# A decoder layer with mixture-of-experts work on one Trainium2 core: two routed epochs become three, with a gap, and gathers move into the attention slots

## The chip, the cores and the metric

The kernel runs on one core of a Trainium2 chip. The metric is device time in microseconds, from the first to the last instruction of one execution. The kernel before was timed three times: 1183.29, 1188.66 and 1189.15 us, median 1188.66 us.

## The reference, cut to what matters

Sixteen steps (the first axis of x), each of 256 tokens with 256 features, all in float32. Three sublayers, each followed by a layer norm:

```python
x = layernorm(x + time_mix(x))            # k, v, r projections; a decaying sum over steps; W_out
x = layernorm(x + cross_attention(x, ctx))  # 16 heads of 16, softmax over 256 context rows
# mixture of experts, 16 experts of width 128, 4 chosen per token, plus a shared one
weights, idx = gate(x, w_gate)
combine = (one_hot(idx, E) * weights[..., None]).sum(1)
g = silu(einsum('th,efh->tef', x, w1_e)); u = einsum('th,efh->tef', x, w3_e)
routed = einsum('tef,ehf,te->th', g * u, w2_e, combine)
x = layernorm(x + routed + swiglu(x, w1_s, w3_s, w2_s))
```

The decaying sum makes step s of the time mix depend on step s-1. The experts' work of a step depends on that step alone.

## The kernel before, in words

Five engines run programs written out by hand, tied by semaphores. The order of the work is a table of *slots*: each of the 16 steps has 8 slots, and in slot (s, g) every engine does its share for pair of heads g of step s (scores, clip and maximum, exponentials, transposes, values), and beside it pieces of the steps s+2 and s+1 (time mix, projections) and of the step s-1 (output projection, router, shared expert). Slots are numbered u = 8 (s + 2) + g, so (0, 0) is 16 and the first unit behind the last slot is TAIL = 144. On VectorE the two instructions that mark a slot are the clip of a pair of heads (L1255, reads bS) and the maximum (L1257); the clip in slot (s, g) is that of the pair two slots later, so a stretch between "clip 8k" and "clip 8k + 8" runs from slot (k-1, 6) to slot (k, 5).

*Routing.* A token's four copies are scattered by an indirect DMA into rows that are sorted by expert (`Xs`); GpSimd's `send(s - 2, part)` issues them in four parts of two in step s (L1656). The rows of an expert are worked on in blocks of 128; because each expert's last block is only partly filled, an *epoch* of n steps has 8n + 16 blocks, or 4n + 8 *pairs* of blocks. An epoch needs a *plan* once its last step is routed: VectorE counts and numbers the blocks (`plan`), TensorE turns the columns (`turn_plan`), VectorE writes the tables (`tables`) and finds each token's row in the result (`locate`, in parts of four steps each). The experts' blocks that are not full must hold finite numbers. For epoch 0 SyncE's `pad` writes 16 blocks behind the rows after the plan; for a later epoch `fill` writes the whole of `Xs` ahead of time.

*A pair.* SyncE fetches two blocks (`fetch`, L468); TensorE transposes them (`turn_rows`, L774), multiplies by the expert's two up weights (`gate_up`, L792), transposes the hidden rows (`turn_hidden`, L815) and multiplies down (`down`, L835); ScalarE takes the tanh and copies, VectorE makes the hidden rows (`hidden`, L1366, L1375); SyncE puts the result into `Ys`. In a slot, one pair runs in this way beside the attention work. In the tail, a *unit* is one pair, or one of 16 units that apply an expert densely to the last step, which isn't routed.

*Where it stands.* START = slot (11, 6) = 110. Epoch 0 has 9 steps and 44 pairs, epoch 1 has 6 steps and 32 pairs: 76 pairs and 16 dense units, 92 units in a row from u = 110. 34 pairs lie in slots, 58 units in the tail. Its first ten units stand beside the rest of step 15.

*Back to tokens.* For each half step (128 tokens) of the 15 routed steps GpSimd issues four indirect DMAs (`gather`, L1680), VectorE adds the four rows with their weights to the stored sum (`combine`, L1499), takes the moments of a whole step, and a later `finish` normalises; SyncE stores. All 30 halves stand in the tail, one per 1.7 units. GpSimd has them behind all its step work; gather 0 waits until every pair of epoch 0 is written, gather 18 (the first of epoch 1) for every pair of epoch 1.

Of the kernel before, what the change touches and what calls it, by code (L numbers as in the profile page):

```python
# [76 lines left out]
EPOCHS = [Epoch(0, 0, 9, 0), Epoch(1, 9, 6, 44)]  # L77
# [13 lines left out]
START = slot_of(11, 6)  # L91
TAIL = slot_of(L, 0)
AHEAD, LATE, BASES, XBUFS = 4, 3, 5, 3
# [7 lines left out]
LAST_LOCATE = {TAIL + 7: 0, TAIL + 8: 1}  # L101
FIRST = TAIL - START
# [11 lines left out]
def decoder_layer(nc, x, xT, ctxT, vecs, rows, wproj, wctx, wo, w1, w3, w2, wg, ident, sel, sel2, picks, below, out):  # L114
# [4 lines left out]
    with ExitStack() as ctx:  # L119
# [153 lines left out]
        s_fill = sem("s_fill")  # L273
# [128 lines left out]
        def _(sp):  # L402
# [50 lines left out]
            def fetch(i):  # L453
                e = PAIR_EPOCH[i]
                if i == e.pair:
# [4 lines left out]
                    if e.k:  # L460
                        sp.wait_ge(s_fill, 16 * E)
# [24 lines left out]
            def slot(s, g):  # L486
                a, b, t, u = s + 1, s + 2, s - 1, slot_of(s, g)
                i = u - START
                if s in PLANS and g == 1:
# [9 lines left out]
                if 0 <= i - 2 < ROUTED:  # L499
                    put(i - 2)  # L500
                if i == -2:
                    for k in range(XBUFS):
                        fetch(k)
                if 0 <= i < ROUTED:
                    fetch(i + XBUFS)
                if 0 <= t < L and g == 7:
                    sp.wait_ge(d_acc.sem, d_acc.at(t))
                    sp.dma_start(Base[t], stg[:, :, :]).then_inc(s_base, 16)

            def tail(u):  # L510
                i = u - START
# [29 lines left out]
        def _(pe):  # L541
# [218 lines left out]
            def turn_rows(i):  # L760
# [8 lines left out]
                if 2 <= i <= FIRST:  # L769
                    pe.wait_ge(a_y.sem, a_y.at(i - 2))  # L770
# [29 lines left out]
            def turn_hidden(i):  # L800
# [8 lines left out]
                else:  # L809
                    if i:  # L810
                        pe.wait_ge(a_y.sem, a_y.at(i - 1))
                    if i + 1 < ROUTED:
# [7 lines left out]
            def down(i, w):  # L820
                pe.wait_ge(a_h.sem, a_h.at(i))
                w2f = W2[:, :, :].rearrange("p c d -> p (c d)")
                if i == ROUTED:
                    pe.wait_ge(d_cols.sem, d_cols.at(1))
                    pe.wait_ge(d_rows.sem, d_rows.at(1))
# [22 lines left out]
            def slot(s, g):  # L848
                n, a, b, t = 8 * s + g, s + 1, s + 2, s - 1
                i = slot_of(s, g) - START  # L850
# [23 lines left out]
                if 0 <= i - 1 < ROUTED:  # L874
                    turn_hidden(i - 1)
                if 0 <= i < ROUTED:
                    if i == 0:
                        load_weights(0, 0)
                        load_weights(0, 1)
                    gate_up(i, weights[i])  # L880
                    load_weights(i + 1, 0)
                if 0 <= i - 1 < ROUTED:
                    down(i - 1, weights.pop(i - 1))
                if 0 <= i < ROUTED:
# [26 lines left out]
                if 0 <= i + 1 < ROUTED:  # L911
                    turn_rows(i + 1)

            def tail(u):
                i = u - START
# [31 lines left out]
        def _(act):  # L947
# [142 lines left out]
            def slot(s, g):  # L1090
                n, a, b, t = 8 * s + g, s + 1, s + 2, s - 1
                i = slot_of(s, g) - START
                heads, A, B, T = 0 <= n < PAIRS, 0 <= a < L, 0 <= b < L, 0 <= t < L
                if 0 <= i < ROUTED:
# [11 lines left out]
                if 0 <= i - 1 < ROUTED:  # L1106
                    copy_hidden(i - 1)
                if 0 <= n + 1 < PAIRS:
                    exps(n + 1, 0)
                if 0 <= i < ROUTED:  # L1110
                    tanh_gate(i)
                if 0 <= i - 1 < ROUTED:
                    copy_y(i - 1)
# [20 lines left out]
            def tail(u):  # L1134
                i = u - START
# [26 lines left out]
        def _(dve):  # L1162
# [349 lines left out]
            def slot(s, g):  # L1512
                n, a, b, t, u = 8 * s + g, s + 1, s + 2, s - 1, slot_of(s, g)
                i = u - START
# [37 lines left out]
                if 0 <= i < ROUTED:  # L1552
                    hidden(i)
                if T and g == 5:
# [7 lines left out]
            def tail(u):  # L1562
                i = u - START
# [39 lines left out]
        def _(pool):  # L1603
# [42 lines left out]
            def send(s, part):  # L1646
# [3 lines left out]
                if s == EPOCHS[1].first and part == 0:  # L1650
# [110 lines left out]
```

## Time and profile before

| | before |
|---|---|
| timed runs | 1183.29, 1188.66, 1189.15 us |
| the profiled execution's own time | 1170.67 us |
| its span | 1168.8 us |
| TensorE, VectorE, ScalarE, GpSimd busy | 1051.5, 845.3, 651.4, 573.5 us |
| granted TensorE clock, mean | 0.962 of 2.4 GHz |

The span is what the rows below count in: their times start at its first instruction. The profiled execution was 18 us (1.5%) shorter than the median of the timed runs, so a number read from it is a part of 1170.67 us, and a difference worked out from it is added to the median.

### The profile page before, as it was taken

The page shows a single profiled execution, that of the slowest core. Times are in us where ns is not written, and L with a number is a line of the kernel's source. Part 1 is how long each engine was busy: PE and PEld are TensorE (multiplying, and loading weights), DVE is VectorE, ACT ScalarE, POOL GpSimd, SP SyncE. Part 2 cuts the span into 40 slices and gives each one's busy share as a digit, 9 for nine tenths or more (in the row PEclk, how much of TensorE's full clock was granted, in tenths as well). Part 3 has the DMA queues.
Part 4 walks back from the last instruction along what each step waited for, and adds up shares of the span by engine and source line. Part 5 has one row for each costly group of instructions (what it writes and reads, how often), then busy time and mean ns, then how long its engine had stood idle before and what let it go on. Part 6 is the DMA issues. An engine that isn't in the chain of part 4 may idle for free.

```text
span 1168.8 us, 21336 instructions
## 1 busy us (share of the span) xinstructions
PE 1051.5 (90%) x6580; PEld 808.0 (69%) x6580; DVE 845.3 (72%) x1706; ACT 651.4 (56%) x1924; POOL 573.5 (49%) x567
## 2 busy tenths in 40 slices
PE   4688999999999999999887999999999999999780
PEld 2466767767677676776665877877777778787670
DVE  2466798898898988989895756656566362667676
ACT  0257666666666566665564666666767434444220
POOL 5543547548465474563645253251202022777475
PEclk8879999999999999999898999999999999999995
DMA  9604224153251431112102223222223355888444
GB/s 261 191 2 142 84 86 145 54 168 111 95 169 53 144 104 37 53 53 85 59 27 80 81 79 108 84 81 77 91 87 100 95 176 168 248 267 268 149 143 131
DMA packets 110525, 135.47 MB, mean 116 GB/s; under 512 B 10176, under 2 KB 98128, under 8 KB 110416
## 3 DMA queue, kind: packets, MB, share of 16 engines
q1 hardware_dynamic: 98896, 102.63, 27.7%
q0 software_dynamic: 11520, 31.47, 8.6%
q8 instruction: 58, 0.95, 0.3%
q14 instruction: 51, 0.42, 0.1%
HBM read 60.66 MB, written 73.40 MB: 115 GB/s over the span
## 4 chain that ended last, share of the span: by engine, by line
PE 58%; DVE 21%; POOL 6%; issue 6%; ACT 5%; DMA 2%; SPq 2%; DVEq 0%; ACTq 0%; POOLq 0%
PE bS L735 8%; PE bT L562 8%; PE bM L548 6%; PE bY L792 6%; POOL yg L1680 4%; DVE Sc L1255 4%; PE bO L756 4%; DVE nmx L1257 3%; PE bU L665 3%; PE bC L835 3%; PE bU L692 2%; PE bM L555 2%; PE bM L596 2%; ACT Sc L1011 2%; PE bU L555 2%
## 5 line engine op out<-in xcount | busy, mean ns | idle before, releaser
L1011 ACT ACTIVATE Sc<-Sc,nmx 128x256 f32<-128x256 f32 x512 | 252.9, 500 | 0.0
L1255 DVE TENSOR_SCALAR Sc<-bS 128x1024 f32<-128x1024 f32 x128 | 155.1, 1212 | 128.6 <-PE bS L735 128.5
L1019 ACT ACTIVATE PT<-bT 128x512 f32<-128x512 f32 x256 | 151.4, 591 | 165.1 <-PE bT L562 164.1
L562 PE MATMUL bT<-idn,Sc 128*128 128x128 f32 x1024 | 167.2, 287 | 10.2 <-ACT PT L1019 9.6
L562 PEld LDWEIGHTS bT<-idn,Sc 128*128 128x128 f32 x1024 | 114.6, 143 | 84.6 <-issue 54.9
L1656 POOL DMA_INDIRECT Xs<-x,slots x120 | 118.8, 990 | 104.7 <-DVE slots L1349 76.4
L1606 POOL TENSOR_TENSOR rstd<-vpe,mhalf 128x2 f32<-128x2 f32 x48 | 34.7, 725 | 268.1 <-DVE vpe L1180 267.6
L1680 POOL DMA_INDIRECT yg<-Ys,yslots x120 | 118.3, 986 | 86.0 <-DMA Ys<-PT 51.5
L1257 DVE TENSOR_REDUCE nmx<-Sc 128x4 f32<-128x1024 f32 x128 | 156.2, 1220 | 4.4
L735 PE MATMUL bS<-KT,QT 32*128 32x256 f32 x1024 | 149.0, 409 | 3.0 <-DVE Sc L1255 3.0
L735 PEld LDWEIGHTS bS<-KT,QT 32*128 32x128 f32 x1024 | 89.4, 188 | 40.3 <-issue 30.9
L548 PE MATMUL bM<-mix,Wp 128*128 128x256 f32 x384 | 99.9, 406 | 17.7 <-POOL mix L1625 8.1
L792 PE MATMUL bY<-W,xbT 128*128 x440 | 105.1, 382 | 3.2 <-DVE Sc L1375 1.8
L1011 ACT ACTIVATION_READ_ACCUMULATOR Sc<-Sc,nmx 128x1 f32 x512 | 99.0, 193 | 0.0
L548 PEld LDWEIGHTS bM<-mix,Wp 128*128 128x128 f32 x384 | 73.9, 202 | 32.3 <-issue 15.7
L792 PEld LDWEIGHTS bY<-W,xbT 128*128 128x128 f32 x440 | 80.3, 190 | 15.2 <-issue 5.8
L1499 DVE SCALAR_TENSOR_TENSOR acc<-yg,wtok,acc 128x256 f32<-128x256 f32 x120 | 58.3, 486 | 18.0 <-DMA yg<-Ys,yslots 14.7
L756 PE MATMUL bO<-PT,Vs 128*32 128x256 f32 x1024 | 70.6, 395 | 0.1
L1366 DVE SCALAR_TENSOR_TENSOR tgb<-tgb,bY 128x256 f32<-128x256 f32 x63 | 26.1, 415 | 57.9 <-ACT tgb L1064 57.8
L1055 ACT ACTIVATE xbT<-bC 128x512 f32<-128x512 f32 x55 | 32.8, 597 | 56.0 <-PE bS L833 31.5
L1625 POOL TENSOR_TENSOR mix<-mix,xTs 128x512 f32<-128x512 f32 x48 | 62.0, 1291 | 3.8
L665 PE MATMUL bU<-ao,W 128*128 128x256 f32 x256 | 60.7, 380 | 0.8 <-DVE stg L1357 0.8
(211 smaller groups left out, 1992.3 us busy)
## 6 DMA issues: line engine op xcount, KB each, us to landing
Xs<-Wo SPq DMA_DIRECT2D x16, 1664.0 KB, 8.3
xb<-Xs SPq DMA_DIRECT2D x152, 128.0 KB, 2.1
Ys<-PT SPq DMA_DIRECT2D x43, 256.0 KB, 3.3
Ys<-yb SPq DMA_DIRECT2D x33, 256.0 KB, 2.4
W<-w SPq DMA_DIRECT2D x4, 1152.0 KB, 11.1
xTs<-xT SPq DMA_DIRECT2D x16, 256.0 KB, 2.9
x<-x SPq DMA_DIRECT2D x16, 256.0 KB, 4.0
Base<-stg SPq DMA_DIRECT2D x15, 256.0 KB, 2.1
```

Of the source, the lines that this page charges most:

```text
L548: last = mm(dst[:, m, :], w[:, j, m * P:(m + 1) * P], src[:, j, :], start=(j == 0), stop=(j == n - 1))
L562: last = pe.transpose(dst[:, j, t * P:(t + 1) * P], src[:, t, j * P:(j + 1) * P], idn[:, :])
L665: last = mm(N[:, w, :], W13[:, j, c, w, :], x2T[:, j, :], start=(j == 0), stop=(j == ND - 1))
L735: last = mm(cut[:, m, t, :], QT[r:r + HB, s % 2, odd, j, t * P:(t + 1) * P], KT[r:r + HB, s % 2, j, :], start=True, stop=True)
L756: last = mm(cols(bO)[HB * c:HB * (c + 1), i, :], v, PT[:, (QUAD * q + c) % RING, k, :], start=(m == 0 and k == 0), stop=(m == 1 and k == N ...
L792: last = mm(cols(gu_bank(i))[:, b, :], xbT[:, i % 2, j, b, :], wj[:, bass.ds(w[b], 2 * F)], start=(j == 0), stop=(j == ND - 1))
L1011: last = fn(Sc[:, n % 3, m, t, :], Sc[:, n % 3, m, t, :], ACT.Exp, bias=nmx[:, n % 3, m, t:t + 1], accum_out=rs[:, s % 2, t, h:h + 1])
L1019: fn(flat(PT[:, h % RING]), bT[:, :], ACT.Copy).then_inc(a_pt.sem, 1)
L1255: ts(Sc[:, n % 3].rearrange("p m t k -> p (m t k)"), flat(bS[:, :, :]), CLAMP, -CLAMP, ALU.min, ALU.max).then_inc(d_clip.sem, 1)
L1257: dve.tensor_reduce(flat(nmx[:, n % 3]), Sc[:, n % 3].rearrange("p m t k -> p (m t) k"), AX.X, ALU.max, negate=True).then_inc(d_max.sem, 1)
L1656: pool.indirect_dma_start(Xs[EPOCH_OF[s].k], bass.IndirectOffsetOnAxis(ap=slots[:, s % 2, q:q + 1], axis=0), x2[:, s % 2, q // TOPK, :], N ...
L1680: pool.indirect_dma_start(yg[:, j % AHEAD, k, :], None, Ys[e.k], bass.IndirectOffsetOnAxis(ap=yslots[:, l, q:q + 1], axis=0)).then_inc(s_y ...
```

## The change

Epochs of 7, 5 and 3 steps take the place of epochs of 9 and 6. With 16 blocks more for the third epoch there are 84 pairs rather than 76, and 100 units. The first 36 pairs start in slot (8, 6), the step in which epoch 0 is planned, and end in (13, 1). The slots (13, 2) to (13, 5) have no pair; in them epoch 1 is planned. From (13, 6) on a pair stands in every slot again, 18 of them, and the rest follows in the tail. So 54 pairs lie in slots (34 before) and 46 units in the tail (58 before). Epoch 2 is planned in the tail, where epoch 1 was. GpSimd's program of the steps 13 to 16 is written out: gather 0 stands in step 13, gathers 1 to 8 in every second slot of the steps 14 and 15, the other 21 one per 2 1/3 units in the tail, and `pace` holds each of them, and most of the sends there, until VectorE has made the hidden rows of the slot before (`d_t2`). A half step is combined three slots after its gather. The stored sums of the steps 0 to 4 are loaded from slot (12, 1) on. `fill` runs for epoch 1 in the steps 0 to 5 (16 times 1408 KB; before 16 times 1664 KB in the steps 0 to 7) and for epoch 2 in the steps 9 to 12 (16 times 896 KB).

```diff
-EPOCHS = [Epoch(0, 0, 9, 0), Epoch(1, 9, 6, 44)]
+EPOCHS = [Epoch(0, 0, 7, 0), Epoch(1, 7, 5, 36), Epoch(2, 12, 3, 64)]
+LAST = EPOCHS[-1]
...
-START = slot_of(11, 6)
+START, AGAIN = slot_of(8, 6), slot_of(13, 6)
+FRESH = [0, EPOCHS[1].pair]
+BEGIN = AGAIN - EPOCHS[1].pair
...
+def unit(u):
+
+    if u < START + EPOCHS[0].pairs:
+        return u - START if u >= START else None
+    return u - BEGIN if u >= AGAIN else None
...
-COMBINED = [START + EPOCHS[0].pairs + 7 + 17 * j // 10 for j in range(NT * DENSE)]
+GATHERED = [slot_of(13, 5)] + [slot_of(14, 1) + 2 * j for j in range(8)] + [TAIL + 7 + 7 * j // 3 for j in range(NT * DENSE - 9)]
+COMBINED = [u + 3 for u in GATHERED]
...
-BASE_AT = {TAIL + 6 + l: l for l in range(BASES)}
+BASE_AT = {slot_of(12, 1) + l: l for l in range(BASES)}
...
-SUMMED = START + UNITS + 4
+SUMMED = BEGIN + UNITS + 4
...
@@ SyncE, slot
-                if 0 <= s < E // 2 and g in (1, 6):
-                    fill(2 * s + g // 6)
+                if 0 <= s < 6 and g in (0, 2, 6) and 3 * s + g // 2 - g // 6 < E:
+                    fill(EPOCHS[1], 3 * s + g // 2 - g // 6)
+                if 9 <= s < 13 and g in (0, 2, 3, 6):
+                    fill(EPOCHS[2], 4 * (s - 9) + (0, 2, 3, 6).index(g))
...
-                if i == -2:
+                if unit(u + 2) in FRESH:
                     for k in range(XBUFS):
-                        fetch(k)
+                        fetch(unit(u + 2) + k)
...
@@ TensorE, turn_rows
-                if 2 <= i <= FIRST:
+                if i in FRESH and i:
+                    pe.wait_ge(a_y.sem, a_y.at(i - 1))
+                elif 2 <= i <= FIRST:
                     pe.wait_ge(a_y.sem, a_y.at(i - 2))
...
@@ VectorE, slot
-                if 0 <= i < ROUTED:
+                if i is not None:
                     hidden(i)
+                if u in HALF_AT:
+                    combine(HALF_AT[u])
...
@@ GpSimd
+            def pace(u):
+
+                i = unit(u - 1)
+                if i is not None and i < UNITS:
+                    pool.wait_ge(d_t2.sem, d_t2.at(i))
+
             def gather(j):
...
+                pace(GATHERED[j])
                 if j >= AHEAD:
                     pool.wait_ge(d_sum.sem, d_sum.at(j - AHEAD))
...
                 send(s - 2, 3)
+                if s == 13:
+                    gather(0)
                 if B:
                     sums(b)
+
+            def step_14():
+                send(12, 0)
+                gather(1)
+                rsqrt(1, 13)
+                rsqrt(0, 15)
+                pace(slot_of(14, 2))
+                send(12, 1)
+                add_bo(15)
+                gather(2)
+                pace(slot_of(14, 4))
+                send(12, 2)
+                gather(3)
+                pace(slot_of(14, 6))
+                send(12, 3)
+                gather(4)
...
-            for s in range(-2, L + 1):
+            for s in range(-2, 14):
                 step(s)
-            for j in range(NT * DENSE):
+            step_14()
+            step_15()
+            step_16()
+            for j in range(9, NT * DENSE):
                 gather(j)
```

`step_15` and `step_16` go on in the manner of `step_14`, with the sends of the steps 13 and 14 and the gathers 5 to 8 (none in step 16).

The order of the instructions shows this at two places. The first is TensorE behind the plan of epoch 0. Before, in the steps 10 and 11 (the slots (10, 5) and (10, 6)), only attention and projections follow (bS scores, bT turned probabilities, bM and bU projections):

```order
L665 MATMUL bU<-ao,W 128x256 x4
L548 MATMUL bM<-mix,Wp 128x256 x4
L735 MATMUL bS<-KT,QT 128x256 x4
L562 MATMUL bT<-idn,Sc 128x128 x4
L548 MATMUL bM<-mix,Wp 128x256 x4
L756 MATMUL bO<-PT,Vs 32x256 x8
L562 MATMUL bT<-idn,Sc 128x128 x4
```

Now the same place is in step 8, and the first pair's rows stand in it (L794 is `turn_rows`, L812 `gate_up`, L866 the loads of the weights' places):

```order
L683 MATMUL bU<-ao,W 128x256 x4
L566 MATMUL bM<-mix,Wp 128x256 x4
L794 MATMUL bC<-idn,xb 128x128 x4
L753 MATMUL bS<-KT,QT 128x256 x4
L580 MATMUL bT<-idn,Sc 128x128 x4
L566 MATMUL bM<-mix,Wp 128x256 x4
L866 TENSOR_LOAD w_of
L866 ISA x2
L866 TENSOR_LOAD w_of
L866 ISA x2
L812 ISA
L812 MATMUL bY<-W,xbT 128x256
```

The transposes of the fetched rows moved to the end of slot (8, 5), the very step of the plan; before they stood at the end of slot (11, 5), a step and more behind it. The same piece stands a second time in slot (13, 5).

The second place is GpSimd's program from step 14 on. Before, sends, then 24 gathers in one piece (six half steps), with nothing but their own waits between them (rstd is a reciprocal root, x1b the biased rows):

```order
L1606 TENSOR_TENSOR rstd<-vpe,mhalf 128x2
L1666 TENSOR_TENSOR x1b<-x,bo_row 128x256 x2
L1656 DMA Xs<-x,slots 26752x256 x6
L1606 TENSOR_TENSOR rstd<-vpe,mhalf 128x2
L1656 DMA Xs<-x,slots 26752x256 x8
L1606 TENSOR_TENSOR rstd<-vpe,mhalf 128x2
L1656 DMA Xs<-x,slots 26752x256 x6
L1680 DMA yg<-Ys,yslots 128x256 x24
```

Now, in the steps 14 and 15:

```order
L1681 DMA Xs<-x,slots 14464x256 x2
L1691 TENSOR_TENSOR x1b<-x,bo_row 128x256 x2
L1712 DMA yg<-Ys,yslots 128x256 x4
L1681 DMA Xs<-x,slots 14464x256 x2
L1712 DMA yg<-Ys,yslots 128x256 x4
L1681 DMA Xs<-x,slots 14464x256 x2
L1712 DMA yg<-Ys,yslots 128x256 x4
L1681 DMA Xs<-x,slots 14464x256 x2
L1712 DMA yg<-Ys,yslots 128x256 x4
L1631 TENSOR_TENSOR rstd<-vpe,mhalf 128x2 x2
L1681 DMA Xs<-x,slots 14464x256 x2
L1712 DMA yg<-Ys,yslots 128x256 x4
```

Sends and gathers (L1712) alternate, four DMAs to a half step, and the roots that the next norms need stand behind a gather.

## Rows read from the trace of the kernel before

**Rows 1.** The page, part 1: busy us (share) xinstructions of each engine

```profile
PE 1051.5 (90%) x6580; PEld 808.0 (69%) x6580; DVE 845.3 (72%) x1706; ACT 651.4 (56%) x1924; POOL 573.5 (49%) x567
```

**Rows 2.** Stretches of the run: start:end length, busy by engine, clock, DMA

```profile
471.50:519.20 47.70, 45.37 (x313) 33.43 (x314) 43.03 (x76) 31.59 (x100) 28.15 (x28) 1.00 0.14 44
519.20:577.30 58.10, 52.03 (x325) 38.10 (x325) 53.29 (x109) 32.76 (x102) 31.27 (x29) 0.91 0.26 89
577.30:633.40 56.10, 45.91 (x306) 33.00 (x305) 43.02 (x76) 31.39 (x99) 28.12 (x27) 0.93 0.14 45
633.40:705.10 71.70, 71.28 (x451) 56.61 (x452) 46.15 (x92) 45.49 (x129) 27.98 (x27) 0.98 0.28 88
705.10:776.40 71.30, 70.88 (x457) 56.52 (x458) 44.94 (x92) 46.59 (x131) 28.04 (x27) 1.00 0.27 86
776.40:845.90 69.50, 69.08 (x449) 54.94 (x449) 44.85 (x92) 46.09 (x130) 19.84 (x20) 1.00 0.26 81
845.90:899.00 53.10, 52.95 (x363) 41.36 (x364) 31.37 (x65) 37.06 (x107) 8.46 (x9) 1.00 0.29 95
899.00:970.40 71.40, 66.44 (x390) 56.02 (x391) 36.41 (x133) 32.28 (x83) 8.47 (x9) 1.00 0.43 130
970.40:1135.80 165.40, 151.79 (x778) 127.55 (x776) 108.50 (x290) 63.13 (x160) 109.32 (x114) 0.99 0.70 211
1135.80:1168.80 33.00, 4.72 (x14) 3.55 (x14) 20.29 (x58) 0.38 (x1) 20.74 (x23) 0.58 0.44 136
```

**Rows 3.** Groups by line, 776.4 to 845.9: xcount | busy us, mean ns | idle

```profile
L1255 DVE TENSOR_SCALAR Sc<-bS 128x1024 f32<-128x1024 f32 x9 | 11.0, 1224 | 14.0 <-PE bS L735 14.0
...
L792 PE MATMUL bY<-W,xbT 128*128 x64 | 15.1, 379 | 0.0
...
L835 PE MATMUL bC<-W,hTb 128*128 x32 | 8.3, 381 | 0.4 <-ACT hTb L1075 0.4
...
L774 PE MATMUL bC<-idn,xb 128*128 128x128 f32 x32 | 4.9, 274 | 0.0
```

**Rows 4.** Time line of VectorE, step 10: start us, us, line, what

```profile
537.81 0.16 DVE L1416 TENSOR_SCALAR bcnt<-bM 128x16 f32<-128x16 f32 x1
...
541.93 1.21 DVE L1255 TENSOR_SCALAR Sc<-bS 128x1024 f32<-128x1024 f32 x1
...
561.26 1.22 DVE L1255 TENSOR_SCALAR Sc<-bS 128x1024 f32<-128x1024 f32 x1 [1.62 <-PE bS L735]
...
563.66 1.52 DVE L1476 TENSOR_TENSOR stg<-eids,numb 128x512 f32<-128x512 f32 x1
...
573.37 1.22 DVE L1255 TENSOR_SCALAR Sc<-bS 128x1024 f32<-128x1024 f32 x1
```

**Rows 5.** Time line of GpSimd, step 10

```profile
573.80 0.96 POOL L1656 DMA_INDIRECT Xs<-x,slots  x1 [0.30 <-issue]
```

**Rows 6.** One line: the sends, and their way to landing

```profile
L1656 POOL DMA_INDIRECT Xs<-x,slots x120: 954/962/1205, 151.8 to 943.9; - x120
...
DMA to landing us min/median/max: 2.4/2.5/6.3
```

**Rows 7.** Time line of SyncE, step 11

```profile
626.52 5.88 SPq L468 DMA_DIRECT2D xb<-Xs  x6
```

**Rows 8.** Time line of TensorE, step 11

```profile
630.18 1.11 PE L774 MATMUL bC<-idn,xb 128*128 128x128 f32 x4 [6.34 <-DMA xb<-Xs]
```

**Rows 9.** Time line of VectorE, dense units and what follows them

```profile
1100.49 0.48 DVE L1499 SCALAR_TENSOR_TENSOR acc<-yg,wtok,acc 128x256 f32<-128x256 f32 x1 [5.17 <-DMA yg<-Ys,yslots]
...
1155.04 2.04 DVE L1499 SCALAR_TENSOR_TENSOR acc<-yg,wtok,acc 128x256 f32<-128x256 f32 x4 [1.90 <-DMA yg<-Ys,yslots]
...
1160.50 1.00 DVE L1499 SCALAR_TENSOR_TENSOR acc<-yg,wtok,acc 128x256 f32<-128x256 f32 x2 [0.72 <-DMA yg<-Ys,yslots]
```

**Rows 10.** One line: the gathers, xcount and duration

```profile
L1680 POOL DMA_INDIRECT yg<-Ys,yslots x120: 942/957/1200, 984.3 to 1157.2; - x120
```

**Rows 11.** Who TensorE waited for, 970.4 to 1135.8: us, times, longest

```profile
PE bT L795 <- DVE Sc L1381: 5.6, 2, 4.5
```

More of the change, by code:

```diff
@@ L498, in slot @@
                     load_rows(b)
-                if 0 <= i - 2 < ROUTED:
-                    put(i - 2)
-                if i == -2:
+                if done is not None:
+                    put(done)
+                if unit(u + 2) in FRESH:
                     for k in range(XBUFS):
-                        fetch(k)
-                if 0 <= i < ROUTED:
+                        fetch(unit(u + 2) + k)
+                if i is not None and not any(f <= i + XBUFS < f + XBUFS for f in FRESH):
                     fetch(i + XBUFS)
@@ L873, in slot @@
                     first_part(b, 2)
[L874 to L879, printed above, removed]
[L880 to L884 removed]
+                if prior is not None:
+                    turn_hidden(prior)
+                if i is not None:
+                    if i in FRESH:
+                        load_weights(i, 0)
+                        load_weights(i, 1)
+                    gate_up(i, weights[i])
+                    if i + 1 not in FRESH:
+                        load_weights(i + 1, 0)
+                if prior is not None:
+                    down(prior, weights.pop(prior))
+                if i is not None and i + 1 not in FRESH:
                     load_weights(i + 1, 1)
@@ L1649, in send @@
                     return
-                if s == EPOCHS[1].first and part == 0:
-                    pool.wait_ge(s_fill, 16 * E)
+                if s and s == EPOCH_OF[s].first and part == 0:
+                    pool.wait_ge(s_fill[EPOCH_OF[s].k], 16 * E)
                 if part == 0:
@@ L1698, in step, with step_15, step_16 @@
                 send(s - 2, 3)
+                if s == 13:
+                    gather(0)
                 if B:
                     sums(b)
+            def step_14():
[13 more added lines that the diff above has]
+                gather(4)
+            def step_15():
+                pace(slot_of(15, 0))
+                send(13, 0)
+                gather(5)
+                rsqrt(1, 14)
+                pace(slot_of(15, 2))
+                send(13, 1)
+                gather(6)
+                pace(slot_of(15, 4))
+                send(13, 2)
+                gather(7)
+                pace(slot_of(15, 6))
+                send(13, 3)
+                gather(8)
+            def step_16():
+                pace(TAIL)
+                send(14, 0)
+                pace(TAIL + 1)
+                send(14, 1)
+                rsqrt(1, 15)
+                pace(TAIL + 3)
+                send(14, 2)
+                pace(TAIL + 4)
+                send(14, 3)
             pool.iota(numb[:, :], [[1, 2 * E]], base=0, channel_multiplier=0, allow_small_or_imprecise_dtypes=True).then_inc(s_numb, 1)
```

71 lines of the change are left out of this document (38 added, 33 removed).

## The prediction

> **What bounds the kernel now.** I read the page's first part, then cut the span into stretches at the clips that mark eight slots, and only then the time lines at the edges of the stretches. The page says that TensorE is busy 1051.5 of 1168.8 us [rows 1]. The stretches say where that differs [rows 2]. Eight slots without pairs take 47.7 us (471.5 to 519.2); eight with pairs 71.3 us (705.1 to 776.4), with TensorE busy 70.9. So a pair in a slot costs (71.3 - 47.7) / 8 = 2.95 us. In the stretch with pairs VectorE waits 14.0 us for the scores ahead of nine clips, and TensorE waits for nearly nothing [rows 3]: TensorE is the bound. In the tail behind the first ten units (970.4, the hidden rows of pair 34 + 10 = 44, to 1135.8, those of unit 91) 47 units take 165.4 us, 3.52 us each, with TensorE busy 151.8, 3.23 each. Behind the last unit come 33.0 us with TensorE nearly idle [rows 2], while half steps are combined 5.46 us apart (1155.04, 1160.50), each after a wait for its gather [rows 9]: there GpSimd sets the pace, with four gathers of 0.96 us [rows 10] and what lies between them.
>
> The two stretches with neither full pace are the plan (519.2 to 577.3, 58.1 us) and the start of the pairs (577.3 to 633.4, 56.1 us): 18.8 us above two times 47.7. Their clock is 0.91 and 0.93, and 0.98 just after [rows 2].
>
> **The sum, part by part, against the profiled span of 1168.8 us.**
>
> *More pairs in slots.* The steps 9, 10, 11 are in full pairs as well as 12, and half of 8 and 13 are re-made. I lay out the clips from 423.8 (47.7 before 471.5, a step like the one shown) to 899.0. Before: 47.7, 47.7, 58.1, 56.1, 71.7, 71.3, 69.5, 53.1 = 475.2.
>
> *Step 8, plan and start in one step.* Of the plan's 10.4 us (58.1 - 47.7) the chain from 537.81 to 541.93 is 4.1, and from `locate` on (563.66 to 573.37) 9.7 lie between two clips, of which some is caught up [rows 4]. Now the fetch of pair 0 follows in that same step, and it must wait for the sends of step 6. In step 10 of before the last of these was issued at 573.80 [rows 5]; it lands 2.5 us later, 576.3 [rows 6]. From SyncE's first fetch (626.52) to TensorE's transposes (630.18) it took 3.66 [rows 7, 8], so these would start at 580.0, and the next clip 3.2 later as before (630.18 to 633.4), 583.2. Without plan and start it would have stood at 519.2 + 47.7 = 566.9. So plan and start together cost 16.3, less than the 18.8 of before, because the wait for the rows overlaps `locate`. Step 8: 64.0. The 16 pads on SyncE are issued well before. Behind the waiting fetch on SyncE stand only the rows x of step 10, needed a step later, and the first fills.
>
> *Steps 9 to 12.* 71.7 + 3 x 71.3 = 285.6. *Step 13*: four slots with pairs, four without, (47.7 + 71.3) / 2 = 59.5; the last pair's hidden and down part 1.4 (its share by L835 is 8.3 / 8 = 1.0, and two transposes); plan and start again 16.3, less 2.1 for `locate` over 5 rather than 7 steps: 75.1. *Step 14* 69.5 + 0.4 for the start (71.7 - 71.3), *step 15* 53.1 as before. Together 64.0 + 285.6 + 75.1 + 69.9 + 53.1 = 547.7, that is 72.5 us more than before.
>
> *Combines in slots.* Seven halves move onto VectorE in the steps 14 and 15, 2.04 us each [rows 9] and moments for every second. VectorE is busy 44.9 of 69.5 us there and waits for TensorE [rows 2, 3], so most of it is hidden; in slots 6 the router fills VectorE too. Bounds: 0, and all of it, 7 x 2.04 + 3 x 1.2 = 18. I take 4, near the lower end, since the rows show TensorE as the bound, and 1 for the two halves at the start of the tail.
>
> *Gathers in slots.* Nine half steps at four times 1.26 us (0.96 and 0.30 issue) are 5.1 us, two slots apart, 17.8 us: GpSimd has the room, busy 19.8 of 69.5 [rows 2]. Behind each paced gather wait a send and the root for the next norm; gather 1 and 5 wait for the hidden rows of slot g = 0 and end in slot 1, and the moments come in slot 2. Gather 0 stands before `sums(15)`, which waits for slot (13, 6) anyhow. I cost this at nothing; if the cover is gone, it is 5 us once, in step 13.
>
> *Fills.* 16 x 896 KB more traffic beside pairs. DMA share there is 0.27 [rows 2] and the fetches run three slots ahead, some 25 us. Nothing; bound above, 2.
>
> *Tail.* From unit 64, which stands at u = 154 as unit 44 did before, to unit 99 are 35 intervals rather than 47. Full price 3.52 gives 123.2; the floor is TensorE's 3.23, 113.1. Some of the difference was a stall: a combine waits 5.17 us for its gather [rows 9], and TensorE then 5.6 for dense hidden rows [rows 11], which comes from gather 18 being held back until all of epoch 1 is written. Gather 24, held in the same way now, stands at unit 96, eight units behind the last put. So I take 118: 47.4 less.
>
> *Behind the last unit.* Before 33.0 us. Now gather 26 is held until unit 99's hidden rows exist, and 27, 28 and 29 follow it on GpSimd: 4 x 5.46 = 21.8, then landing, combine, moments, root, norm and store, which took 1168.8 - 1160.5 = 8.3 and 1 to 2 of landing before it: 31 to 32 us. I take 32, 1 less. Nothing is won where the tail has its largest idle time: this is the main reason for the forecast.
>
> Sum: 72.5 + 4 + 1 - 47.4 - 1 = +29.1 us. In words: 20 more pairs in slots at 2.95 are 59 dearer, 12 fewer units in the tail save 47, and a second plan and start with its half-empty slots costs the rest. The eight additional pairs are 8 x 3.5 = 28 us of TensorE work by L792, L835 and L774 [rows 3], about the whole difference. The profiled execution would be 1170.67 + 29.1 = 1199.8. The timed median of before was 18 us above its profiled execution; I add the difference to the median: 1188.66 + 29.1 = 1217.8, say 1218.
>
> **A rule on the shared port.** The sends, issued among VectorE's full load, take 954 to 1205 ns, median 962 [rows 6]; the gathers of the tail 942 to 1200, median 957 [rows 10]. So no row shows an indirect DMA held up by VectorE. The Trainium skill ("SBUF — State Buffer", Who interferes with whom) has it that VectorE in a two-port mode locks GpSimd out of their shared port pair for a whole instruction, and with it the writing of descriptors for GpSimd's DMAs; by it gathers among the attention's instructions would be slower than in the tail. The rows above don't bear it out for the sends, which stand in the same slots. What it would do here is rival 4.
>
> **Rivals.**
> 1. *Stalls add up at the new places.* The combines are exposed (18 instead of 4), since clip, router and combine stand in one program and the scores wait for the clip. For it: slot 6 has the router's chain. Against: 14.0 us of waiting ahead of nine clips. 1218 + 14 = 1232. Chance 0.15.
> 2. *The last gathers are ready.* If GpSimd catches up, only the dense sum, moments, norm and store stand behind the last unit, some 11 us (8.3 and the sum) rather than 32: -21, and units at the floor, -5. 1218 - 26 = 1192, within 0.5%. Against it: `pace` ties gather 26 to unit 99. Chance 0.06.
> 3. *Pairs ride free in the attention slots* (the other side). If in the steps 8 to 13 VectorE sets the pace, a pair costs there only its own VectorE time, twice 0.41 us. For it: VectorE is busy 43.0 of 47.7 us in a step without pairs, nearly TensorE's 45.4 [rows 2]. 20 x (2.95 - 0.83) = 42.4 less: 1218 - 42 = 1176, faster. It decides once a pair in a slot costs less than 2.95 - 29.1 / 20 = 1.5 us. Against it: steps 12 and 13 of before already ran in this way, at 2.95. Chance 0.06.
> 4. *Gathers held up by VectorE.* Each of the four of a half step is held for one clip, 1.22 us [rows 4]: 4 x (1.26 + 1.22) = 9.9 us, still under 17.8 between two gathers, so only gather 0 would push `sums(15)`, by at most 5: 1223. Chance 0.03.
>
> **The numbers.** The forecast holds 0.70, its own range is 1208 to 1228. To the rivals' times is added that the timed runs stood 18 us from the profiled one, so the median can move by some of it. The range is 1199 to 1238: it takes in rival 1, rival 4 and most of the forecast with cheap tail units, and leaves the rivals 2 and 3 out. This kernel's measurement can tell 0.5% (6 us) from no change. Faster (below 1183): 0.06, rival 3. Within: 0.07, rival 2 and the edge of the forecast (0.01). Slower: 0.87, the rest.
>
> **What would show it.** In the profile after: clips eight slots apart by about 71 us in the steps 9 to 12 (right) or below 60 (rival 3). A wait of TensorE for xb ahead of the transposes at (8, 5), some 5 to 7 us, and again at (13, 5). The last clip (899.0 before) near 976. 35 units in about 118 us. From the last hidden rows to the end 30 to 33 us; 11 would be rival 2. TensorE busy about 1080 us. VectorE waiting less for the scores, and TensorE for the clip in the steps 14 and 15, would be rival 1. The prediction is wrong if a pair in a slot costs under 2.5 us or if the last 33 us shrink.

## The result, and the profile after

The changed kernel takes 1211.51 us (median of 10 timed runs, 1203.77 to 1217.65), the kernel before 1187.14 us (10 runs, 1173.03 to 1191.17). The ratio is 1.0232, with a 95% interval of 1.0184 to 1.0279: slower by 24 to 28 us. The forecast was 1218 us, 2.45% above the 1188.66 us that were known when it was made. The profiled execution took 1206.22 us with a span of 1204.4 us, 35.6 us more than that of before. The timed runs differ by less than the two profiled ones, which stand 16.5 us (before) and 5.3 us (after) below their medians.

The page's first part of the changed kernel (busy us, share of the span, count), to set beside [rows 1]:

```profile
PE 1084.3 (90%) x6724; PEld 836.7 (69%) x6724; DVE 846.0 (70%) x1741; ACT 669.0 (56%) x1956; POOL 573.8 (48%) x567
```

TensorE has 144 more products, 18 for each of the eight additional pairs, and is busy 33 us longer; VectorE and GpSimd are busy as long as before. In e1_tight, e3_nine_left_out and e7_seven_in_slots, whose mean clock was higher (0.958 to 0.965 instead of 0.951), the same products kept TensorE busy 26 to 27 us longer than before (1077.4 to 1078.4 us), so some 6 of the 33 us belong to the clock of this execution. The stretches of the changed kernel, cut at the same places as [rows 2] (the first is step 5, then from the clip of slot (7, 6) on; 1054.5 and 1167.0 are the hidden rows of the units 64 and 99):

```profile
282.00:334.70 52.70, 50.36 (x315) 36.78 (x314) 43.23 (x76) 31.70 (x100) 28.22 (x28) 0.90 0.28 95
430.00:494.10 64.10, 52.90 (x321) 38.12 (x322) 51.00 (x104) 32.62 (x101) 30.84 (x29) 0.86 0.27 87
494.10:565.10 71.00, 70.58 (x447) 56.01 (x448) 46.11 (x91) 45.48 (x129) 27.97 (x27) 0.98 0.41 128
565.10:636.80 71.70, 71.05 (x457) 56.47 (x458) 44.87 (x91) 46.48 (x131) 28.03 (x27) 1.00 0.43 140
636.80:708.20 71.40, 70.98 (x457) 56.42 (x458) 44.88 (x91) 46.48 (x131) 28.04 (x27) 1.00 0.44 139
708.20:779.70 71.50, 71.08 (x457) 56.54 (x458) 44.93 (x92) 46.47 (x131) 28.03 (x27) 1.00 0.47 149
779.70:853.40 73.70, 61.30 (x395) 47.05 (x395) 52.89 (x112) 40.15 (x117) 32.55 (x31) 0.94 0.26 85
853.40:923.70 70.30, 69.88 (x439) 55.31 (x440) 50.78 (x103) 45.11 (x128) 31.59 (x32) 0.97 0.32 100
923.70:976.80 53.10, 52.95 (x363) 41.36 (x363) 41.35 (x91) 37.07 (x107) 21.62 (x23) 1.00 0.42 126
976.80:1054.50 77.70, 70.56 (x405) 59.46 (x404) 45.13 (x159) 33.49 (x86) 24.99 (x27) 0.98 0.48 149
1054.50:1167.00 112.50, 106.93 (x548) 90.29 (x547) 73.05 (x198) 41.92 (x108) 65.40 (x68) 1.00 0.63 190
1167.00:1204.40 37.40, 3.41 (x16) 2.37 (x14) 20.25 (x58) 0.77 (x2) 19.82 (x22) 0.61 0.39 116
```

| | before | after, forecast | after |
|---|---|---|---|
| eight steps ahead of step 8 | 374.1 | 374.1 | 380.2 |
| step 8: plan and first start | 47.7 | 64.0 | 64.1 |
| steps 9 to 12 | 47.7, 58.1, 56.1, 71.7 (233.6) | 285.6 | 285.6 |
| step 13: plan and second start | 71.3 | 75.1 | 73.7 |
| steps 14, 15 | 69.5, 53.1 | 123.0 + 4 | 70.3, 53.1 |
| last clip to unit 64 (44) | 71.4 | 72.4 | 77.7 |
| to the last unit | 165.4 | 118 | 112.5 |
| behind the last unit | 33.0 | 32 | 37.4 |

### The profile page after: what moved, and what is told of

The parts are those of the page before. It is cut to its first block, busy times and chain, and to the rows that moved or that the text cites. A ratio compares the mean times of both kernels' runs of the same rounds, so it can differ in the third digit from the quotient of the medians.

```text
span 1204.4 us, 22014 instructions
## 1 busy us (share of the span) xinstructions
PE 1084.3 (90%) x6724; PEld 836.7 (69%) x6724; DVE 846.0 (70%) x1741; ACT 669.0 (56%) x1956; POOL 573.8 (48%) x567
## 4 chain that ended last, share of the span: by engine, by line
PE 65%; DVE 17%; issue 6%; POOL 5%; ACT 4%; DMA 2%; SPq 1%; DVEq 0%; ACTq 0%; POOLq 0%
PE bS L753 9%; PE bT L580 8%; PE bY L812 8%; PE bM L566 7%; PE bO L774 4%; PE bC L855 4%; PE bU L683 3%; DVE Sc L1278 3%; PE bC L794 2%; PE bM L614 2%; PE bU L710 2%; PE bM L573 2%; PE bU L573 2%; DVE nmx L1280 2%; POOL yg L1712 2%
## 5 line engine op out<-in xcount | busy, mean ns | idle before, releaser
L1712 POOL DMA_INDIRECT yg<-Ys,yslots x120 | 117.8, 982 | 103.5 <-DVE Sc L1398 41.6
L753 PE MATMUL bS<-KT,QT 32*128 32x256 f32 x1024 | 151.6, 415 | 1.7 <-DVE Sc L1278 1.7
L812 PE MATMUL bY<-W,xbT 128*128 x552 | 133.3, 385 | 5.0 <-DVE Sc L1398 4.7
L566 PE MATMUL bM<-mix,Wp 128*128 128x256 f32 x384 | 102.5, 414 | 16.9 <-POOL mix L1650 8.0
L812 PEld LDWEIGHTS bY<-W,xbT 128*128 128x128 f32 x552 | 101.7, 193 | 18.9 <-issue 6.8
L1389 DVE SCALAR_TENSOR_TENSOR tgb<-tgb,bY 128x256 f32<-128x256 f32 x77 | 31.8, 414 | 65.4 <-ACT tgb L1086 65.4
L1077 ACT ACTIVATE xbT<-bC 128x512 f32<-128x512 f32 x69 | 41.2, 597 | 62.6 <-PE bC L794 40.0
L1658 POOL TENSOR_TENSOR wkv<-wkv,eu 128x512 f32<-128x512 f32 x16 | 16.7, 1042 | 108.0 <-DVE wkv L1250 108.0
```

The source lines that it names most:

```text
L566: last = mm(dst[:, m, :], w[:, j, m * P:(m + 1) * P], src[:, j, :], start=(j == 0), stop=(j == n - 1))
L753: last = mm(cut[:, m, t, :], QT[r:r + HB, s % 2, odd, j, t * P:(t + 1) * P], KT[r:r + HB, s % 2, j, :], start=True, stop=True)
L812: last = mm(cols(gu_bank(i))[:, b, :], xbT[:, i % 2, j, b, :], wj[:, bass.ds(w[b], 2 * F)], start=(j == 0), stop=(j == ND - 1))
L1712: pool.indirect_dma_start(yg[:, j % AHEAD, k, :], None, Ys[e.k], bass.IndirectOffsetOnAxis(ap=yslots[:, l, q:q + 1], axis=0)).then_inc(s_y ...
```

## The experiments

The first four share a chip and the runs of the kernel before (median 1187.81 us), the last four another such set (1189.9 us). Ratios are to the kernel before in the same set, with their 95% intervals in brackets; "by ratios" means the difference of the run's ratio to the changed kernel's 1.0232. For e3 and e5 these intervals overlap the changed kernel's (1.0184 to 1.0279) widely, and for e2, e6 and e7 their ends still touch it, so with these five the stretches of the profile carry the argument more than the total.

**e1_tight.** The 21 gathers of the tail one per 2 units.

```diff
-... + [TAIL + 7 + 7 * j // 3 for j in range(NT * DENSE - 9)]
+... + [TAIL + 7 + 2 * j for j in range(NT * DENSE - 9)]
```

> The changed kernel with the 21 gathers of the tail one per 2 units rather than one per 2 1/3, so that the last is held until unit 98 or so and not issued as the fourth behind unit 99. Theory A (what stands behind the last unit is set by where the table puts the last gathers, not by GpSimd's speed): the stretch from the last hidden rows to the end falls from 37.4 us to about 37.4 - 3 x 5.5 = 21 us, the units before it stay near 3.2 us each; time 16 us below the changed kernel's, about 1195. Rival B (GpSimd or VectorE is at its limit in the tail, so that gathers put earlier only slow the units): the units grow to 3.5 us and more, the time stays within 4 us of the changed kernel's.

1196.4 us, ratio 1.0123 (1.0080 to 1.0165): 15 us less than the changed kernel by medians, 13 by ratios. Its stretches from the last clip, from unit 64, and behind unit 99:

```profile
972.30:1050.00 77.70, 70.53 (x403) 59.40 (x403) 45.34 (x160) 33.60 (x86) 24.92 (x27) 0.98 0.48 149
1050.00:1161.30 111.30, 106.18 (x544) 89.49 (x543) 78.70 (x214) 41.79 (x108) 73.83 (x78) 1.00 0.70 210
1161.30:1186.50 25.20, 4.10 (x20) 3.02 (x18) 14.12 (x42) 0.77 (x2) 10.24 (x12) 0.69 0.31 95
```

The last stretch fell by 12.2 us, from 37.4 to 25.2; 21 was expected. The units didn't grow: 111.3 us for 35 intervals, 3.18 each. Theory A holds, rival B falls: the table, not an engine at its limit, had put these gathers too late. It falls short of 21 because two half steps and not one are still gathered behind the last unit, eight DMAs from 1160.66 to 1170.50 at GpSimd's own pace.

**e2_tail_gathers.** All 30 halves in the tail, no `gather` in the steps 13 to 15.

```diff
-GATHERED = [slot_of(13, 5)] + [slot_of(14, 1) + 2 * j for j in range(8)] + [...]
+GATHERED = [TAIL + 7 + 17 * j // 10 for j in range(NT * DENSE)]
```

> The changed kernel with all 30 half steps gathered in the tail, one per 1.7 units, none in the slots. Theory A (gathers and combines in slots are hidden, and GpSimd needs 5.4 us per half): the steps 14 and 15 get about 1 us shorter, the start of the tail about 5; GpSimd then needs 30 x 5.4 = 162 us from about 1045, so that the end comes at about 1215 in the profile, 8 to 14 us later than with the changed kernel. Rival B (the nine halves in slots cost more than they bring): no more than the changed kernel's time, 1200 to 1211.

1222.45 us, ratio 1.0335 (1.0267 to 1.0403): 12 us more by ratios. Step 14, last clip to unit 64, the units, and what stands behind them:

```profile
857.80:927.30 69.50, 69.07 (x439) 54.78 (x440) 46.13 (x90) 45.16 (x128) 19.73 (x20) 0.98 0.25 81
980.50:1052.50 72.00, 67.60 (x397) 57.10 (x397) 36.03 (x133) 32.21 (x83) 22.05 (x23) 1.00 0.44 136
1052.50:1173.60 121.10, 108.78 (x555) 91.45 (x553) 89.44 (x242) 43.62 (x111) 85.06 (x89) 1.00 0.68 203
1173.60:1223.10 49.50, 4.71 (x14) 3.61 (x14) 28.72 (x79) 0.38 (x1) 33.53 (x36) 0.55 0.45 136
```

Behind the last unit are 49.5 us, with GpSimd busy 33.5. In exchange step 14 is 0.8 us shorter and the start of the tail 5.7. Theory A holds: gathers in slots bring more than they cost, in a kernel with three epochs. In step 13, which here has no gather, TensorE's wait at the second start is shorter than the changed kernel's 10.15 us (shown further down):

```profile
854.67 1.12 PE L794 MATMUL bC<-idn,xb 128*128 128x128 f32 x4 [8.92 <-DMA xb<-Xs]
```

**e3_nine_left_out.** Without the DMAs and sums of the nine halves.

```diff
-                for k in range(TOPK):
+                r = j - 9
+                for k in range(TOPK if r >= 0 else 0):
```

> The changed kernel without the four gathers and four sums of each of the nine halves that stand in slots or at the start of the tail (steps 0 to 3 and half of step 4 lack their routed part); their moments, roots and norms stay. Theory A: this work is hidden in the slots, and only the piece of 2.04 us in the unit in which epoch 2 is planned is not (TensorE waited 3.2 us there and its clock fell): 3 to 7 us less than the changed kernel, nearly all of it between the last clip and unit 64. Rival B (combines in slots are exposed, 2.04 us each): 14 to 18 us less, most of it in the steps 14 and 15.

1203.45 us, ratio 1.0185 (1.0119 to 1.0252): 6 us less by ratios. Step 14, and last clip to unit 64:

```profile
851.60:921.40 69.80, 69.37 (x439) 55.02 (x440) 47.28 (x95) 45.15 (x128) 19.51 (x20) 0.97 0.26 80
974.60:1048.80 74.20, 69.00 (x403) 58.33 (x403) 39.67 (x148) 33.51 (x86) 19.07 (x20) 1.00 0.46 144
```

The gain is 0.5 us in step 14, 1.3 in step 13 (72.4 instead of 73.7 us) and 3.5 at the start of the tail: theory A. The seven sums in slots are covered.

**e4_early_fetch.** The kernel *before*, with the first fetches ahead of the loads in SyncE's slot (11, 4).

```diff
+                if i == -2:
+                    for k in range(XBUFS):
+                        fetch(k)
                 if 0 <= a < L and 0 <= b < L and g == 4:
                     if s + 3 < L:
                         load_turned(s + 3)
                     load_context(b)
...
-                if i == -2:
-                    for k in range(XBUFS):
-                        fetch(k)
```

> The kernel before (two epochs, nothing in slots but pairs) with one edit on SyncE: in slot (11, 4) the three first fetches stand ahead of the loads for later steps, the first of which waits for GpSimd's mixes until 624.4. Theory A (the 6.3 us in which TensorE waited for xb there came from that order on SyncE, not from the sends): the wait goes, and the slower clock behind it, 6 to 9 us less than the kernel before, about 1180. Rival B (the wait is only replaced by one for the mixes, or VectorE is late in that slot anyhow): within 2 us of the kernel before.

1175.08 us, ratio 0.9903 (0.9849 to 0.9957): 11.5 us less than the kernel before by the ratio, 5 to 18 by its interval, and the fastest of all. TensorE at the end of slot (11, 5), to set beside [rows 8]:

```profile
629.30 1.99 PE L548 MATMUL bM<-mix,Wp 128*128 128x256 f32 x8
631.13 0.60 PE L774 MATMUL bC<-idn,xb 128*128 128x128 f32 x4
```

The wait of 6.34 us is gone and the transposes take 0.60 us instead of 1.11. The stretches that were 56.1 and 71.7 [rows 2]:

```profile
584.70:632.80 48.10, 44.26 (x306) 32.26 (x305) 43.03 (x75) 31.23 (x99) 26.96 (x26) 1.00 0.12 40
632.80:703.20 70.40, 69.97 (x451) 55.61 (x452) 45.01 (x92) 45.66 (x130) 29.24 (x29) 1.00 0.31 99
```

8.0 and 1.3 us less, 9.3 together. Theory A holds. The rows had been ready; a load that waits for GpSimd stood in front of them in one queue. The two profiled executions as wholes differ by only 1.1 us (1168.8 and 1167.7), since the steps 3 and 4, ahead of the edit, took 49.3 and 51.0 us in this one.

**e5_later_start.** First pair in slot (9, 0).

```diff
-START, AGAIN = slot_of(8, 6), slot_of(13, 6)
+START, AGAIN = slot_of(9, 0), slot_of(13, 6)
```

> The changed kernel with the first pair in slot (9, 0) rather than (8, 6); the number of pairs in slots stays 54, since the stretch without pairs ahead of the second start shrinks from four slots to two. Theory A (TensorE's 6.9 us wait for xb at (8, 5) comes from starting in the step in which the last sends of the epoch go out, and two slots later they have landed): the wait goes and the slower clock behind it, 6 to 9 us less than the changed kernel, about 1203. Rival B (the wait is covered by VectorE's lateness after the tables anyhow): within 2 us of the changed kernel.

1204.45 us, ratio 1.0169 (1.0089 to 1.0250): 7 us less, with wide intervals. The steps 8 and 9:

```profile
442.00:497.80 55.80, 51.89 (x325) 37.59 (x326) 51.94 (x104) 32.62 (x102) 30.84 (x29) 0.91 0.25 81
497.80:563.10 65.30, 62.86 (x408) 48.63 (x407) 44.88 (x87) 41.74 (x121) 28.05 (x27) 1.00 0.44 141
```

They take 121.1 instead of 135.1 us; two pairs moved out of them account for 5.9, the wait (now gone) and its slower clock for the other 8.1. Theory A. The second start gained too, which wasn't expected: step 13 holds two pairs more here, 5.9 us, but took only 1.0 us longer (74.7 instead of 73.7), and TensorE waited 5.72 us for xb instead of 10.15. By the stretches that is 13 us in all, by the ratio 7 to 8 with an interval that holds both.

**e6_later_again.** Second start in slot (14, 0).

```diff
-START, AGAIN = slot_of(8, 6), slot_of(13, 6)
+START, AGAIN = slot_of(8, 6), slot_of(14, 0)
```

> The changed kernel with the second start in slot (14, 0) rather than (13, 6): 52 pairs in slots and 48 units in the tail, everything in the tail's table unmoved. Theory A: TensorE's 10.2 us wait for xb at (13, 5) goes (-9); two pairs cost 3.2 in the tail instead of 2.95 in a slot (+0.5); the last gathers stand two units earlier against the last unit, so 5 us less lie behind it: together 12 to 15 us less than the changed kernel, about 1198. Rival B (the wait is covered): only the 5 of the last gathers, about 1206.

1196.67 us, ratio 1.0102 (1.0014 to 1.0191): 15 us less by both. The steps 13 and 14, and behind the last unit:

```profile
791.50:855.40 63.90, 60.70 (x399) 47.25 (x400) 52.88 (x112) 40.36 (x118) 28.72 (x27) 1.00 0.24 76
855.40:921.30 65.90, 62.37 (x400) 48.12 (x399) 50.78 (x100) 41.22 (x120) 35.47 (x36) 0.97 0.36 109
1171.70:1202.50 30.80, 3.03 (x14) 2.37 (x14) 17.13 (x49) 0.52 (x2) 15.51 (x17) 0.60 0.35 107
```

129.8 instead of 144.0 us for the two steps, of which 5.9 are the two pairs; 6.6 less at the end. Theory A. The profiled execution was the slowest of its four (1204.36 us; the fastest took 1186.31): its clip of slot (7, 6) already stands 10.4 us later than the changed kernel's, so its whole span, 1202.5 us, shows hardly any gain.

**e7_seven_in_slots.** Seven halves in slots, 23 in the tail.

```diff
-GATHERED = [slot_of(13, 5)] + [slot_of(14, 1) + 2 * j for j in range(8)] + [TAIL + 7 + 7 * j // 3 for j in range(NT * DENSE - 9)]
+GATHERED = [slot_of(13, 5)] + [slot_of(14, 1) + 2 * j for j in range(6)] + [TAIL + 7 + 7 * j // 4 for j in range(NT * DENSE - 7)]
```

> The changed kernel with seven halves gathered in slots rather than nine, and the other 23 in the tail one per 1 3/4 units, the last at unit 99. Theory A: the combine that stood in the unit in which epoch 2 is planned is gone from there, so that the stretch from the last clip to unit 64 falls from 77.7 to about 72 us; behind the last unit remain about 22 us instead of 37; units 3.3 instead of 3.2 (+3). 17 us less than the changed kernel, about 1194, a little below the one with one gather per 2 units. Rival B (GpSimd's 5.4 us per half against 1.75 units of 3.2 us is too tight, and the gathers fall behind): 30 us and more behind the last unit, about 1205.

1193.09 us, ratio 1.0112 (1.0039 to 1.0185): 14 to 18 us less. From the last clip, from unit 64, and behind unit 99:

```profile
973.30:1046.80 73.50, 69.00 (x403) 58.33 (x404) 39.72 (x144) 33.44 (x86) 23.74 (x25) 1.00 0.46 143
1046.80:1165.40 118.60, 108.38 (x549) 89.69 (x547) 87.18 (x238) 42.28 (x109) 81.44 (x85) 1.00 0.69 211
1165.40:1188.50 23.10, 3.03 (x14) 2.37 (x14) 11.37 (x34) 0.44 (x2) 6.63 (x8) 0.64 0.27 85
```

73.5, 118.6, 23.1: the start of the tail won 4.2, the end 14.3, and the units paid 6.1. Theory A, though against e1_tight the intervals can't tell a gain.

**e8_all.** The edits of e5, e6 and e7 together.

> All three edits on the changed kernel: starts in slots (9, 0) and (14, 0), seven halves in slots and the rest one per 1 3/4 units. Theory A (the parts are independent): -7 - 8 - 17 - 2 us, about 1178, 9 us below the kernel before and 3 above that kernel with the earlier fetch. So three epochs would about break even with two, at best, since eight more pairs are paid. Rival B (GpSimd is the bound in the tail, whose last unit now comes earlier against it): 1190 or more.

1180.22 us, ratio 0.9959 (0.9908 to 1.0011): no difference from the kernel before that can be told, and 0.6% (7 us) above the kernel of e4_early_fetch (the intervals overlap a little). Step 8, step 13, the units and the end:

```profile
440.30:496.10 55.80, 51.91 (x325) 37.65 (x325) 51.95 (x105) 32.60 (x102) 30.79 (x29) 0.91 0.24 81
...
775.80:842.70 66.90, 65.58 (x427) 51.65 (x428) 53.55 (x115) 43.22 (x124) 29.30 (x28) 1.00 0.27 88
...
1040.60:1158.30 117.70, 109.58 (x557) 90.82 (x556) 87.13 (x238) 43.08 (x110) 85.62 (x89) 1.00 0.74 224
1158.30:1178.10 19.80, 6.54 (x19) 4.60 (x18) 8.05 (x25) 0.77 (x2) 2.01 (x3) 0.59 0.13 43
```

The parts added up give -7 -15 -14 = -36 us against the changed kernel; measured are -31 to -32. So with two starts moved by two slots and the gathers spread anew, three epochs take as long as two did, though TensorE still has the eight additional pairs.

## Why the prediction was right, and where it was off

**Pairs in slots, 20 at 2.95 us: right.** The steps 9 to 12 took 71.0, 71.7, 71.4 and 71.5 us, 285.6 together as forecast. Rival 3 (pairs ride free) is out. The fills, which stand in the same steps and raise the DMA share from 0.27 to between 0.41 and 0.47, cost at most 0.4 us a step (71.3 us before), near the nothing that was forecast.

**Plan and start in one step: right in the sum.** Forecast 64.0, measured 64.1. SyncE, GpSimd and TensorE of the changed kernel in step 8:

```profile
482.29 0.40 SPq L419 DMA_DIRECT2D xTs<-xT  x1
...
487.73 6.22 SPq L480 DMA_DIRECT2D xb<-Xs  x6
```

```profile
483.73 0.96 POOL L1681 DMA_INDIRECT Xs<-x,slots  x1 [0.30 <-issue]
```

```profile
490.95 1.12 PE L794 MATMUL bC<-idn,xb 128*128 128x128 f32 x4 [6.93 <-DMA xb<-Xs]
```

SyncE is past the load that waits for GpSimd's mixes at 482.29, but then waits for the sends: the last is issued at 483.73, the first fetch at 487.73, and TensorE goes on at 490.95 after 6.93 us. So from the send's issue to the fetch it took 4.0 us, not the 2.5 of [rows 6] (of the four sends issued from 470 to 484 the slowest took 3.7 us to land). On the other side the send stands 53.7 us behind the step's first clip, not 54.6, and fetch to transposes took 3.2 us, not 3.66. That these differences cancel to 0.1 us is luck. The second start, in step 13:

```profile
850.18 1.12 PE L794 MATMUL bC<-idn,xb 128*128 128x128 f32 x4 [10.15 <-DMA xb<-Xs]
```

It waited 10.15 us, 3.2 more than at the first start. For 2.7 of them TensorE was ready earlier against the last send (2.4 us before its issue at 842.46; at the first start 0.3 behind it), since VectorE's `locate` is shorter and covers less. From the send's issue to the fetch (845.73) it took 3.3 us, 0.7 less than at the first start, and from there to the transposes 4.45 us, 1.2 more; the four DMAs of gather 0 are issued in between. e2 and e3, which have no gather there, show that this is the gather's doing: there it took 3.2 us again and the wait was 8.9 us, while e1 and e7, which have it, waited 10.1 and 10.2. How it holds up the fetch isn't shown. I had taken off 2.1 us for the shorter `locate`; the wait took it back, but the step was 1.4 us shorter than forecast all the same (in e1 and e7, with the same work in it, it took 75.3 and 75.4 us, at a granted clock of 0.92 instead of 0.94, so the 1.4 us are no more than what differs between executions). e4, e5 and e6 show what a wait at such a start costs with its slower clock, 8 to 9 us each.

**Combines in slots: 4 forecast, 0.8 measured** (step 14 70.3 for 69.5, of which 0.4 was to be the start); e3 says 0.5. Rival 1 is out. VectorE's waiting for the scores did cover them: in step 14 it fell from 14.0 us [rows 3] to 3.9, while TensorE waited only 0.4 us for anything. More sums in that step would soon have nothing left to hide in.

**Start of the tail: 1 forecast, 6.3 measured.** This is, for its size, the term that was most off. VectorE's and TensorE's rows in u = 146, where the plan of epoch 2 begins, and behind it:

```profile
1015.05 2.04 DVE L1522 SCALAR_TENSOR_TENSOR acc<-yg,wtok,acc 128x256 f32<-128x256 f32 x4
1017.00 0.73 DVE L1209 TENSOR_SCALAR acc<-acc,mv,rstd 128x256 f32<-128x256 f32 x2
1017.65 0.41 DVE L1389 SCALAR_TENSOR_TENSOR tgb<-tgb,bY 128x256 f32<-128x256 f32 x1
1018.10 0.42 DVE L1398 TENSOR_TENSOR Sc<-tgb,bY 128x256 f32<-128x256 f32 x1
```

```profile
1018.76 3.54 PE L812 MATMUL bY<-W,xbT 128*128 x8 [3.16 <-DVE Sc L1398]
```

A sum (2.04 us) and a norm (0.73) stand between the plan and the hidden rows of unit 56; TensorE waits 3.16 us for them, and its next products take 3.54 us instead of 1.99 at the lower clock. I had counted two sums but not looked at what stands in the same unit. Without the sum, in e2, e3 and e7, that wait is 0.55, 1.20 and 0.56 us and the next products take 1.99 us each time; with it, in e1 and e5, the wait is 3.16 us again and the products take 3.52 and 3.77. The whole stretch takes 72.0, 74.2 and 73.5 us in e2, e3 and e7, against 71.4 before; where the last 2 to 3 us of e3 and e7 go wasn't traced.

**Units: 118 forecast, 112.5 measured,** below even the floor of 113.1 that I had taken from TensorE's busy time. That floor was the mean of 32 intervals up to the first dense unit and 15 between dense units, which keep TensorE busy for less (2.9 us each instead of 3.4). The 35 intervals after are 20 and 15. The last 35 intervals of before have that same mix, and their row would have been the one to start from:

```profile
1013.70:1135.80 122.10, 109.98 (x550) 91.17 (x548) 88.18 (x240) 43.46 (x111) 86.81 (x91) 0.99 0.69 211
```

So the full price was 122.1 us and the floor 110.0; the 112.5 lie between them, 9.6 less than before. The dense part (from the hidden rows of the first dense unit to those of the last) gave 6.8 of that, 46.1 instead of 52.9 us: no unit waited for gather 24, and TensorE's waits for dense hidden rows fell from 7.2 to 2.3 us. The direction was right, and more came of it than I had allowed.

**Behind the last unit: 32 forecast, 37.4 measured.** The cause of the 32 was the one named: gather 26 waits for unit 99's hidden rows and three more follow at GpSimd's pace. GpSimd's, VectorE's and SyncE's rows at the end (the last is who SyncE waited for: us, times, longest):

```profile
1168.38 1.03 POOL L1712 DMA_INDIRECT yg<-Ys,yslots  x1 [1.22 <-DVE Sc L1404]
```

```profile
1167.04 0.42 DVE L1389 SCALAR_TENSOR_TENSOR tgb<-tgb,bT 128x256 f32<-128x256 f32 x1
...
1175.34 2.05 DVE L1522 SCALAR_TENSOR_TENSOR acc<-yg,wtok,acc 128x256 f32<-128x256 f32 x4 [3.90 <-DMA yg<-Ys,yslots]
...
1191.83 1.52 DVE L1522 SCALAR_TENSOR_TENSOR acc<-yg,wtok,acc 128x256 f32<-128x256 f32 x3 [0.75 <-DMA yg<-Ys,yslots]
```

```profile
SPq L132 <- PEq L132: 4.4, 1, 4.4
```

From 1167.04 to the last sum are 24.8 us (24.7 before), so the drain itself is as long as it was. The new part is the last row, and the forecast had no term for it: behind the last store SyncE waits 4.4 us for TensorE's sequencer at the end of the kernel, 0.2 before. It is 4.1 to 4.9 us in every run with 84 pairs but e2_tail_gathers (0.2). Why TensorE's sequencer gets there late is open. e1 and e7 show 12 and 14 us of the rest to be the table's doing. Rival 2 (the last gathers are ready) is out for the reason that was given against it: `pace` keeps gather 26 to its place in the table.

**Gathers beside the attention: free for GpSimd and VectorE, as forecast; 1.3 us in step 13.** The 30 gathers between 840 and 976 us of the changed kernel:

```profile
L1712 POOL DMA_INDIRECT yg<-Ys,yslots x30: 942/962/992, 843.7 to 974.9; - x30
```

Median 962 ns, at most 992. Rival 4 is out: no gather was held up by VectorE. The 1.3 us are step 13's 73.7 against 72.4 in e2 and e3, by gather 0's hold on the fetches; I had put that at nothing, and my bound of 5 us was for another reason (`sums(15)`). The rule of the Trainium skill ("SBUF — State Buffer", Who interferes with whom) speaks of VectorE instructions in a two-port mode; whether any here ran in one, no run shows.

**The steps before the change: 0 forecast, 6.1 measured.** Step 5 took 52.7 us where its neighbours took 47.7, with the granted clock at 0.90; the first two steps together took 1.2 us more than before, which wasn't traced. Two groups of eight products of the same size in step 5:

```profile
302.94 3.62 PE L614 MATMUL bM<-Wc,cT 96*128 96x256 f32 x8
...
317.37 1.89 PE L628 MATMUL bM<-cT,Wc 96*128 96x256 f32 x8
```

The first eight take 3.62 us, the second 1.89, and the row of the first has no wait. In the 5 us before them TensorE was busy 4.6, with no wait above 0.4 us. Other executions have such a step at other places and more often (in e4_early_fetch the steps 3 and 4 took 49.3 and 51.0 us), so it is no part of the change. The profiled execution of before had no such step, which goes with its standing 16 us below the median.

**The sum.** Without the steps before the change the profiled span grew by 29.5 us, against a forecast of 29.1. That it is so near is partly luck: step 13, the combines and the units came out 1.4, 3.2 and 5.5 us cheaper than forecast, and the start of the tail and the end 5.3 and 5.4 us dearer. The timed medians grew by 24.4 us, and the forecast of 1218 us was 6.5 us above the 1211.51 measured.

So the kernel is slower mainly for the reason given: three epochs add eight pairs of blocks, 26 to 33 us of TensorE work, to a kernel that TensorE bounds, and the idle time behind the last unit that gathers in slots could have won back was not won, since the table put the last four behind it. The experiments add how much of the loss was not the pairs' own: the two waits at the starts, 8 us each, and the places of the gathers, some 15 us, are together as large as the whole loss, and e8_all, without them, is level with the kernel before. Three epochs still gain nothing: the kernel before with the earlier fetch (e4) is 5 us faster than e8_all by medians, though the intervals overlap. No run has the eight pairs by themselves, so their price rests on the count and on the 2.95 us that a pair in a slot costs.

## What to carry to other kernels

Before work is moved under an engine that bounds the kernel, count what the move adds to that engine: a finer epoch means more half-filled blocks. A drain (the work left behind the last unit) gets shorter only if the table puts the last items early enough for the slower engine; look up which event the last four items wait for. When a mean price is taken over to a new stretch, check that the stretch has the same mix of units. And a start that waits for data should be checked queue by queue: here moving three fetches ahead of one waiting load on SyncE was worth 1% (0.4 to 1.5).

## What the runs showed of the hardware

The time of an execution and its granted TensorE clock go together, for one and the same kernel. Of the 22 executions of the kernel before in the set of e4, the five with a mean clock of 0.960 or more had spans of 1170.9 to 1183.1 us, the eleven at 0.949 or less 1184.4 to 1191.0 us. Stretches at the lower of its two levels (1.2 instead of 2.4 GHz) occur in the middle of steps in which TensorE is busy 45.4 of 47.7 us [rows 2]; they cost 1.6 to 5.0 us a step (49.3 to 52.7 us for a step of 47.7). What sets them off is open.

Four indirect DMAs of GpSimd, issued beside six fetches of SyncE, made these fetches arrive 1.2 us later (4.45 us from the first fetch to TensorE's transposes; 3.21 and 3.19 in e2 and e3 without them), though GpSimd's own time for each, 0.96 us, was the same as elsewhere.
